# Vision-transformer layer with a routed expert MLP: second expert layer computed token by feature, its rows added to the output by indirect DMA

## The chip, the cores and the metric

The kernel runs on one core of one Trainium2 chip. The metric is the device time in microseconds (us) of one execution. A core has TensorE (PE in the profile: matmuls; PEld is its weight load), VectorE (DVE), ScalarE (ACT), GpSimd (POOL) and SyncE (SP, which here only issues transfers). The engines run beside each other, each in its own program order, and are tied together by semaphores.

## The reference

```python
h = tok(x)                                # 64 images, 96x96x3 -> 36 patches + cls = 37 tokens of 192
h = h + attn(layernorm(h))                # 12 heads of 16, causal, LoRA folded into both weights
h = h + ffn(layernorm(h))

def ffn(x, Wg, W1, b1, W2, b2):           # E = 3 experts, 192 -> 768 -> 192
    scores = softmax(mean(x, axis=1) @ Wg.T)        # one choice for each image
    _, idx = top_k(scores, 1)
    h = gelu(einsum('bth,ehf->betf', x, W1) + b1)
    y = einsum('betf,efh->beth', h, W2) + b2
    w = scores * one_hot(idx[:, 0], E)
    return einsum('beth,be->bth', y, w)             # only the chosen expert counts, scaled by its score
```

The output is (64, 37, 192) in float32, 1.82 MB.

## The kernel before

The 64 images go through embedding and attention in NG = 11 groups of GI = 6 images; a tile is TI = 3 images, which is TT = 111 tokens. The tokens stay in SBUF in `h` (token by feature, 22 tiles). The second layer norm is turned to feature by token and kept for all images in `xs`, in float16 as a high and a low half (three slots of 37 columns an image).

After the last group comes the routing: VectorE finds each image's expert and its place in a sorted list. The list is cut into BLOCKS = 9 blocks of BI = 9 slots (BW = 333 columns), and each block belongs to one expert. All 64 images are copied ("sorted") from `xs` to `x_sorted` (the trace calls it sort_room, L559, L422, L1112): 24 by ScalarE, 24 by VectorE, 16 by GpSimd. Each copy writes to an address that is read from `place_i` into a register (TENSOR_LOAD, L289), in loops of eight. TensorE waits for all of them and meanwhile runs `keep_busy(36)`, matmuls of zeros (L603). Slots that no image takes are zero from a memset of the whole room early in the kernel (L410).

Then the expert layers. `hidden` (L822) makes one of six 128-feature pieces of the hidden layer for a block: 5 matmuls of 333 columns. ScalarE applies Gelu (L567), VectorE splits the result into a float16 high half (L1122) and low half (L1124). `outputs` (L836) is feature by token: for each piece 3 matmuls into y_ps[0] (features 0 to 127) and 2 into y_ps[1] (the other 64, high and low weights in one stationary operand), 333 columns each. `beside(j, ...)` interleaves the six pieces of block j with the six of block j - 1. ScalarE copies each finished block to `y_sorted` with the bias (L573).

After the last block comes the return: for each of 22 tiles the three images are picked out of `y_sorted` by register address (L595 on ACT, L436 on POOL, L1148 on DVE, again with TENSOR_LOAD L289), TensorE turns them to token by feature in float32 (L876, and L877, which also adds the two halves), VectorE adds them times the gate to `h` (L1153), and SP stores the rows (L340). A DVE step of tile u waits for a turn, and picks run at most DEPTH = 6 tiles ahead.

Of the kernel before, what the change touches and what calls it, by code (L numbers as in the profile page):

```python
# [7 lines left out]
F32 = mybir.dt.float32  # L8
# [55 lines left out]
BW = BI * TOK  # L64
BLOCKS = (IMAGES + EXPERTS * (BI - 1)) // BI
ROUND = -(-IMAGES // BI)
W_GROUPS = 8
# [10 lines left out]
def vit_layer(nc, x, tok_w, row_add, pos_rows, w_in, lora_in, w_out, lora_out, v_bias, q_bias, k_bias, k_sel, v_sel,  # L78
              causal, ident32, wg, w1, b1, w2, b2, order, tile_sel, slot_sel, fold, steps, out):
    with ExitStack() as ctx:  # L80
# [3 lines left out]
        def sem(name):  # L84
# [39 lines left out]
        w2a_hl = sb("w2a_hl", [128, 2, EXPERTS * FM * 128], F16)  # L124
        w2b_hl = sb("w2b_hl", [128, EXPERTS * FM * 2 * REST], F16)
        b1_sb = sb("b1_sb", [128, EXPERTS * FM])
        b2_sb = sb("b2_sb", [128, EXPERTS * 2])
        fold_sb = sb("fold_sb", [128, REST])
        order_sb = sb("order_sb", [IMAGES, 2 * IMAGES])
        tile_sel_sb = sb("tile_sel_sb", [IMAGES, TALL])  # L130
        slot_sel_sb = sb("slot_sel_sb", [IMAGES, TT])
        steps_sb = sb("steps_sb", [IMAGES, ROUND + BLOCKS])

# [7 lines left out]
        one32 = sb("one32", [128, 1])  # L141
# [32 lines left out]
        gate_tile = sb("gate_tile", [IMAGES, TALL])  # L174
        gate_tok = sb("gate_tok", [TT, TALL])
        begun = sb("begun", [1, 2, BLOCKS])
        place_i = sb("place_i", [1, IMAGES], I32)
        expert_i = sb("expert_i", [1, BLOCKS], I32)
        hid = [sb(f"hid{i}", [128, BW]) for i in range(2)]
        hid_hl = early[:, 0:2 * FM * BW].bitcast(F16)\  # L180
            .rearrange("p (b k m t) -> p b k m t", b=2, k=2, m=FM)
        y_sorted = staged[:, 0:2 * BLOCKS * BW].rearrange("p (c t) -> p c t", c=2)

        y_tile = [room[:, i * 2 * TT:(i + 1) * 2 * TT].rearrange("p (c t) -> p c t", c=2)
                  for room in prob for i in range(2)]
        DEPTH = len(y_tile)
# [10 lines left out]
        sort_zeroed = sem("sort_zeroed")  # L197
# [49 lines left out]
        gates_spread = sem("gates_spread")  # L247
        gates_ready = sem("gates_ready")
        places_ready = sem("places_ready")
        sorted_dve = sem("sorted_dve")  # L250
        sorted_act = sem("sorted_act")
        sorted_pool = sem("sorted_pool")
        hid_done = sem("hid_done")
        gelu_done = sem("gelu_done")
        hid_high = sem("hid_high")
        hid_low = sem("hid_low")
        y_done = sem("y_done")
        y_copied = sem("y_copied")
        picked_act = sem("picked_act")
        picked_dve = sem("picked_dve")  # L260
        picked_pool = sem("picked_pool")
        y_turned = sem("y_turned")
        out_ready = sem("out_ready")
        stored = sem("stored")
# [9 lines left out]
        ACT_SORTS, DVE_SORTS, POOL_SORTS = (0, 3), (3, 6), (6, IMAGES // 8)  # L274

        W2A = EXPERTS * FM * 128
        w2b_pair = w2b_hl[:].rearrange("p (d k) -> p d k", k=2)
        SPLITS = ((w1_sb, w1_hl[:, 0, :], w1_hl[:, 1, :], EXPERTS * 2 * FFN // W_GROUPS),
                  (w2_sb[:, 0:W2A], w2a_hl[:, 0, :], w2a_hl[:, 1, :], W2A // W_GROUPS),
                  (w2_sb[:, W2A:], w2b_pair[:, :, 0], w2b_pair[:, :, 1], EXPERTS * FM * REST // W_GROUPS))  # L280

# [5 lines left out]
        def places(eng, regs, first):  # L287

            eng.load(regs, place_i[0:1, at(first, len(regs))])  # L289
            return [eng.snap(reg, min_val=0, max_val=(BLOCKS * BI - 1) * TOK) for reg in regs]  # L290

        def experts(eng, regs, j):

            eng.load(regs, expert_i[0:1, at(j, len(regs))])
            return [eng.snap(reg, min_val=0, max_val=EXPERTS - 1) for reg in regs]

        def images_of(t):
            return range(TI * t, min(TI * t + TI, IMAGES))

        def picker(t, k):  # L300

            return ("act", "pool", "act" if t % 3 == 0 else "dve")[k]

        def picked_by(name, t):
            return sum(picker(u, i - TI * u) == name for u in range(t + 1) for i in images_of(u))

        @block.sync
        def _(sp):
# [12 lines left out]
            for dst, src in ((w1_sb, w1), (w2_sb, w2)):  # L321
                sp.dma_start(dst[:], src).then_inc(expert_loaded, 16)
            for g in range(3, NG):
                sp.wait_ge(embedded, (g - 2) * TILES + TILES)
                sp.dma_start(x_sb[g % 2][:], x[g]).then_inc(x_loaded[g % 2], 16)
                if g == 3:
                    for dst, src in ((b1_sb, b1), (b2_sb, b2), (tile_sel_sb, tile_sel), (slot_sel_sb, slot_sel),
                                     (steps_sb, steps), (fold_sb, fold), (wg_sb, wg), (order_sb, order)):
                        sp.dma_start(dst[:], src).then_inc(expert_loaded, 16)

            stores = 0
            for first in range(0, TALL, 2):
                tiles = range(first, first + 2) if first + 2 < TALL else ()
                for group in ((first, 2),) if tiles else ((first, 1), (first + 1, 1)):
                    t, count = group
                    n = len(images_of(t)) * TOK
                    rows = out[t * TT:t * TT + count * n, :].rearrange("(t p) d -> p t d", t=count)
                    sp.wait_ge(out_ready, t + count)
                    for a, b in ((0, n // 16 * 16), (n // 16 * 16, n)):
                        sp.dma_start(rows[a:b], h[a:b, t:t + count, :]).then_inc(stored, 16)  # L340
# [905 lines left out]
```

## Time and profile before

| | us |
|---|---|
| median of 3 runs | 341.53 (338.32 to 341.95) |
| the profiled execution | 342.69 |
| its span in the profile | 340.7 |
| time outside the span | 2.0 |

The span is what the rows of the trace cover; the remaining 2.0 us belong to the execution but have no rows. The three runs lie within 3.6 us.

### The profile page before, as it was taken

To read this page: it belongs to the slowest core of one execution; us is meant where nothing else is said; L and a number is where in the kernel's file an instruction comes from. 1 tells how busy PE (TensorE), PEld (TensorE's weight loads), DVE (VectorE), ACT (ScalarE), POOL (GpSimd) and SP (SyncE) were. 2 spreads that over 40 slices of the span, in tenths; PEclk is the share of its full clock that TensorE was granted. 3 is DMA by queue.
4 is the path that set the end of the run, shared out by engine and by line. 5 is a ranking of instruction groups with operands and counts; after the bars stand their busy time and mean duration, and the time that the engine had idled before them with its cause. 6 is when DMAs were issued, how large, how long until landed. Compare 5 with 4: busy or idle time off the path is not lost.

```text
span 340.7 us, 8879 instructions
## 1 busy us (share of the span) xinstructions
PE 298.4 (88%) x3128; PEld 236.5 (69%) x3129; DVE 219.0 (64%) x569; ACT 142.5 (42%) x342; POOL 99.7 (29%) x165
## 2 busy tenths in 40 slices
PE   6988899998989898989898949879899999999675
PEld 2776778787878787878787847634566666666464
DVE  0143839696969696969788774668655555555254
ACT  1022344546363636354545315225454444444231
POOL 0225324435362718181717150316000000000231
PEclk9659999999999999999999969999999999999955
DMA  7596020202020202020000000000000000000034
GB/s 212 159 421 229 2 82 1 84 1 82 2 84 2 82 2 80 2 83 3 2 2 0 2 3 2 2 0 0 2 1 3 0 2 0 0 0 0 10 93 114
DMA packets 7346, 15.76 MB, mean 46 GB/s; under 512 B 2122, under 2 KB 5132, under 8 KB 7056
## 3 DMA queue, kind: packets, MB, share of 16 engines
q1 hardware_dynamic: 6346, 15.00, 13.0%
q8 instruction: 24, 0.39, 0.5%
q10 hardware_dynamic: 966, 0.28, 0.4%
q14 instruction: 10, 0.08, 0.1%
HBM read 13.46 MB, written 1.82 MB: 45 GB/s over the span
## 4 chain that ended last, share of the span: by engine, by line
PE 49%; DVE 25%; issue 12%; ACT 8%; DMA 2%; ACTq 1%; DVEq 1%; POOL 1%; SPq 0%
PE turn_ps L836 7%; PE score_ps L822 6%; PE work_ps L822 6%; PE att_ps L697 5%; PE work_ps L612 5%; PE att_ps L836 4%; PE work_ps L628 4%; ACT k_x L469 4%; DVE row_max L950 4%; DVE v_bd L940 3%; DVE row_sum L962 3%; PE score_ps L670 3%; PE work_ps L649 3%; DVE xn L912 2%; PE work_ps L621 2%
## 5 line engine op out<-in xcount | busy, mean ns | idle before, releaser
L612 PE MATMUL work_ps<-early 128*111 128x192 f32 x264 | 52.7, 355 | 5.9 <-DVE h L893 3.0
L367 POOL TENSOR_TENSOR prob<-prob,inv_sum 128x444 f32<-128x444 f32 x32 | 29.8, 931 | 82.7 <-DVE inv_sum L967 82.7
L612 PEld LDWEIGHTS work_ps<-early 128*111 128x111 f32 x264 | 46.8, 193 | 8.9 <-DVE h L893 4.6
L474 ACT ACTIVATE prob<-prob 128x444 f32<-128x444 f32 x32 | 18.3, 573 | 74.8 <-DVE prob L955 74.8
L697 PE MATMUL att_ps<-prob_t,v_bd 111*64 111x37 f32 x512 | 21.6, 232 | 13.7 <-ACT prob_t L482 13.6
L436 POOL TENSOR_TENSOR prob<-staged,one 128x74 f32<-128x74 f32 x21 | 6.1, 310 | 92.3 <-DVE staged L1134 81.7
L1122 DVE CAST early<-hid 128x333 f32 (+1 forms) x54 | 18.1, 334 | 23.4 <-ACT hid L567 23.2
L836 PE MATMUL turn_ps<-early,w2a_hl 128*128 128x333 f16 x162 | 31.9, 306 | 0.7 <-ACT staged L573 0.7
L1124 DVE TENSOR_TENSOR early<-hid,early 128x333 f32 (+1 forms) x54 | 27.4, 507 | 7.6 <-DVE early L1122 2.1
L697 PEld LDWEIGHTS att_ps<-prob_t,v_bd 111*64 111x64 f32 x512 | 17.9, 140 | 20.6 <-ACT prob_t L482 19.8
L649 PE MATMUL work_ps<-qkv_hl,xn_room 128*128 128x192 f16 x320 | 30.0, 246 | 0.2 <-DVE v_bd L940 0.2
L931 DVE TENSOR_TENSOR xs<-work_ps,xs 128x222 f16<-128x222 f32 (+1 forms) x22 | 8.6, 389 | 31.8 <-ACT xs L493 31.5
L469 ACT ACTIVATE k_x<-work_ps,k_bias_sb,k_sel_sb 96x222 f32<-96x222 f32 x44 | 19.9, 528 | 18.4 <-PE work_ps L628 18.4
L649 PEld LDWEIGHTS work_ps<-qkv_hl,xn_room 128*128 128x128 f16 x320 | 26.1, 98 | 1.5 <-DVE v_bd L940 0.4
L628 PE MATMUL work_ps<-xn_room,qkv_hl 128*128 128x222 f16 x220 | 26.8, 271 | 0.0
L912 DVE TENSOR_SCALAR xn<-h,mean_var,rstd 111x192 f32<-111x192 f32 x44 | 23.6, 578 | 2.2 <-POOL rstd L360 2.2
L822 PE MATMUL score_ps<-sort_room,w_hl 128*128 (+1 forms) x135 | 23.3, 305 | 1.7 <-issue 1.7
L950 DVE TENSOR_REDUCE row_max<-score_ps 128x12 f32<-128x444 f32 x32 | 19.7, 616 | 7.8 <-PE score_ps L670 7.5
L836 PE MATMUL att_ps<-early,w2b_hl 128*128 128x333 f16 x108 | 24.2, 305 | 0.0
L567 ACT ACTIVATE hid<-work_ps,b_sb 128x333 f32<-128x333 f32 x27 | 14.6, 540 | 22.0 <-PE work_ps L822 21.2
L822 PE MATMUL work_ps<-sort_room,w_hl 128*128 (+1 forms) x135 | 23.3, 305 | 0.0
L628 PEld LDWEIGHTS work_ps<-xn_room,qkv_hl 128*128 128x128 f16 x220 | 21.2, 100 | 2.0 <-issue 0.2
(128 smaller groups left out, 547.6 us busy)
## 6 DMA issues: line engine op xcount, KB each, us to landing
early<-in_x SPq DMA_DIRECT2D x10, 666.0 KB, 4.1
staged<-in_w SPq DMA_DIRECT2D x1, 2304.0 KB
staged<-in_w SPq DMA_DIRECT2D x1, 1728.0 KB
out<-h SPq DMA_DIRECT2D x10, 144.0 KB
early<-in_x SPq DMA_DIRECT2D x2, 333.0 KB, 6.8
early<-in_tok_w SPq DMA_DIRECT2D x2, 288.0 KB, 4.5
early<-in_w_in SPq DMA_DIRECT2D x1, 576.0 KB
out<-h SPq DMA_DIRECT2D x10, 22.5 KB
```

Source lines behind the costliest of these rows:

```text
L367: pool.tensor_tensor(pr, pr, inv_sum[i % 2][:].unsqueeze(2).broadcast_to([128, HEADS, TOK]), ALU.mult).then_inc(prob_ready, 1)
L469: act.activation(k_x[:, c, :, b, :], src, ACT.Identity, bias=k_bias_sb[:, c, b:b + 1], scale=k_sel_sb[:, b:b + 1]).then_inc(k_copied, 1)
L474: act.activation(prob[p][:], prob[p][:], ACT.Exp).then_inc(exp_done, 1)
L612: mm = pe.matmul(work_ps[2][0:TT, t * DIM:(t + 1) * DIM], x_sb[n % 2][:, k, t * TT:(t + 1) * TT], tok_w_sb[:, k, :], start=(k == 0), stop= ...
L628: mm = pe.matmul(work_ps[bank][:, c * GT:(c + 1) * GT], qkv_hl[:, wh, kc, first_col + c * HD:first_col + c * HD + 128], xn_t[:, slot, :, 0 ...
L649: mm = pe.matmul(work_ps[(0, 1, 0)[j]][:, b * DIM:(b + 1) * DIM], xn_room[:, t0:t0 + 128], qkv_hl[:, wh, kc, 2 * DIM:3 * DIM], start=(i == ...
L697: mm = pe.matmul(att_ps[r:r + ODD, col:col + TOK], v_bd[:, im, a, :], prob_t[i % 2][:, a, b, :], start=True, stop=True)
L822: mm = pe.matmul(gelu_ps[m][:, 0:BW], w1_hl[:, wh, at(e * (2 * FFN) + (kc * FFN + m * 128), 128)], x_sorted[:, slot, at(j * BW, BW)], star ...
L836: mm = pe.matmul(y_ps[c][:, 0:BW], w[:, at(e * (FM * 128) + m * 128, 128)], hid_hl[:, par, xh, m, :], start=(m == 0 and i == 0), stop=(m = ...
L912: dve.tensor_scalar(xn[w][:, t, :], h[:, n * TILES + t, :], mean_var[w][:, t, 0:1], rstd[w][:, t:t + 1], ALU.subtract, ALU.mult).then_inc( ...
L950: dve.tensor_reduce(row_max[i % 2][:].rearrange("p (r a) -> p r a", r=RG), s, AX, ALU.max)\
L1124: dve.tensor_tensor(hl, hid[m % 2][:], hh, ALU.subtract).then_inc(hid_low, 1)
```

## The change

- **Second expert layer.** `outputs` now makes token by feature: the stationary operand is 128 columns of the hidden halves (three images, 111 tokens, and what lies behind them), the moving operand is 192 columns of the weights. A block has BT = 3 output tiles, each of 6 pieces by 3 terms; a step is half a tile, nine matmuls. One step follows each `hidden` piece of the next block. The hidden buffer has HW = 350 columns a piece, the last 17 zero. The weights are split in two parts instead of three.
- **Return.** VectorE takes each output tile out of PSUM (`take`: y times gate plus gated bias, into `y_out`), ScalarE makes the gated bias (`gate_bias`). GpSimd then adds the tile's 112 rows of 768 bytes to the output in memory by an indirect DMA with an add, one a tile, 27 in all; each waits for `y_taken` of its tile and for `added` of the one before it. Rows without an image go to 112 spare rows that the output tensor now has at its end. The picks, the turns, the 22 adds on VectorE and the stores behind them are gone.
- **h** is stored to the output by SP during attention, 24 transfers, each group's when its `h2_ready` is reached.
- **Gathering.** Routing now makes, for each of 81 slots, its source image (`source_i`), its rows (`row_i`) and gate. Slots are filled from read addresses in program order. Of blocks 0 and 1 ScalarE, VectorE and GpSimd fill three slots each; all slots of blocks 2 to 8 are GpSimd's, tile by tile between its adds. TensorE waits for one block at a time and runs 8 instead of 36 matmuls of zeros. The loops over blocks are unrolled, and TensorE and ScalarE read all nine experts at once. The memset of the sorting room is gone.

```diff
+HW = BW - TT + 128
+SLOTS = BLOCKS * BI
+STILES = SLOTS // TI
+BT = BI // TI
+SR = 112
...
             for g in range(3, NG):
                 sp.wait_ge(embedded, (g - 2) * TILES + TILES)
                 sp.dma_start(x_sb[g % 2][:], x[g]).then_inc(x_loaded[g % 2], 16)
...
+                if g >= 5:
+                    store(g - 5)
+            for n in range(NG - 5, NG):
+                store(n)
+            sp.wait_ge(h_stored, 16 * stores)
+            sp.wait_ge(added, 16 * STILES)
...
+            def add_rows(t):
+
+                pool.wait_ge(y_taken, t + 1)
+                if t > 0:
+                    pool.wait_ge(added, 16 * t)
+                pool.indirect_dma_start(out[:], bass.IndirectOffsetOnAxis(ap=row_i[:, t:t + 1], axis=0),
+                                        y_out[:, t, :], None, bounds_check=ROWS + SR - 1, oob_is_err=True,
+                                        compute_op=ALU.add).then_inc(added, 16)
+
+            sort(range(2 * OWN, 3 * OWN))
+            sort(range(BI + 2 * OWN, BI + 3 * OWN))
+            for j in range(2, BLOCKS + 2):
+                if j == 3:
+                    pool.wait_ge(rows_ready, 2)
+                    pool.wait_ge(h_stored, 16 * H_STORES)
+                for q in range(BT):
+                    if j < BLOCKS:
+                        sort(range(j * BI + q * TI, j * BI + (q + 1) * TI))
+                    if j >= 3:
+                        add_rows((j - 3) * BT + q)
+            for t in range((BLOCKS - 1) * BT, STILES):
+                add_rows(t)
...
+            def gate_bias(t, e):
+                if t >= 3:
+                    act.wait_ge(y_taken, t - 2)
+                act.activation(gated_b2[t % 3][:], b2_sb[:, at(e * DIM, DIM)], ACT.Copy, scale=gate_row[:, t:t + 1])\
+                    .then_inc(bias_gated, 1)
...
-            keep_busy(36)
+            keep_busy(8)
...
+            def outputs(j, e, step):
+
+                t, half = j * BT + step // 2, step % 2
+                if half == 0 and t >= 2:
+                    pe.wait_ge(y_taken, t - 1)
+                for m in range(half * FM // 2, (half + 1) * FM // 2):
+                    pe.wait_ge(hid_low, j * FM + m + 1)
+                    for i, (xh, wh) in enumerate(((0, 0), (0, 1), (1, 0))):
+                        first = (((j % 2) * 2 + xh) * FM + m) * HW + step // 2 * TT
+                        mm = pe.matmul(y_ps[t % 2][:, 0:DIM], hid_flat[:, first:first + 128],
+                                       w2_hl[:, wh, at((e * FM + m) * DIM, DIM)],
+                                       start=(m == 0 and i == 0), stop=(m == FM - 1 and i == 2))
+                if half == 1:
+                    mm.then_inc(y_done, 1)
...
+            for j in range(BLOCKS + 1):
+                if j < 2:
+                    pe.wait_ge(sorted_act, OWN * (j + 1))
+                    pe.wait_ge(sorted_dve, OWN * (j + 1))
+                    pe.wait_ge(sorted_pool, OWN * (j + 1))
+                elif j < BLOCKS:
+                    pe.wait_ge(sorted_pool, 2 * OWN + BI * (j - 1))
                 for m in range(FM):
-                    hidden(j, e1, m, False)
-                    outputs(j - 1, e0, par, m, first)
+                    if j < BLOCKS:
+                        hidden(j, e[j], m)
+                    if j > 0:
+                        outputs(j - 1, e[j - 1], m)
...
+            def take(t):
+
+                dve.wait_ge(y_done, t + 1)
+                dve.wait_ge(bias_gated, t + 1)
+                dve.scalar_tensor_tensor(out=y_out[:, t, :], in0=y_ps[t % 2][0:SR, 0:DIM], scalar=gate_y[:, t:t + 1],
+                                         in1=gated_b2[t % 3][:], op0=ALU.mult, op1=ALU.add).then_inc(y_taken, 1)
+
+            dve.wait_ge(rows_ready, 3)
+            for j in range(BLOCKS):
                 for m in range(FM):
+                    if m == 0 and j >= 2:
+                        take((j - 1) * BT - 1)
+                    half(j, m)
+                    if j > 0 and m in (2, 4):
+                        take((j - 1) * BT + m // 2 - 1)
+            for t in range((BLOCKS - 1) * BT - 1, STILES):
+                take(t)
```

GpSimd's order before, from the end of attention to the return (`prob` is the room for the picked images, `staged` holds `y_sorted`, ISA is register arithmetic):

```order
L420 UNCONDITIONAL_BRANCH [waits xt_high1,xt_low1,sort_zeroed,places_ready]
L420 ISA
L289 TENSOR_LOAD place_i
L290 ISA
L422 ISA
L422 TENSOR_TENSOR sort_room<-xs,one 128x3x37
```

and now, where the first adds stand (`staged` is the room of `y_out`):

```order
L296 TENSOR_LOAD source_i [waits h_stored,rows_ready]
L297 ISA
L432 TENSOR_TENSOR sort_room<-xs,one 128x3x37
L432 ISA
L432 TENSOR_TENSOR sort_room<-xs,one 128x3x37
L432 ISA
L432 TENSOR_TENSOR sort_room<-xs,one 128x3x37
L441 DMA out<-staged,row_i 2480x192 [waits y_taken]
L296 TENSOR_LOAD source_i
L297 ISA
```

Every three slots of blocks 3 to 8 stand ahead of an indirect DMA, and behind those of the tiles before it.

TensorE's order for one piece before, in the middle of the expert layers:

```order
L822 MATMUL work_ps<-sort_room,w_hl 128x333
L836 ISA [waits hid_low]
L836 MATMUL turn_ps<-early,w2a_hl 128x333 x2
L836 ISA
L836 MATMUL turn_ps<-early,w2a_hl 128x333
L836 REGISTER_ALU
L836 MATMUL att_ps<-early,w2b_hl 128x333 x2
```

and now:

```order
L846 MATMUL turn_ps<-w_hl,early 128x192 x9
L832 ISA
L832 MATMUL work_ps<-sort_room,w_hl 128x333 x2
L832 ISA
L832 MATMUL work_ps<-sort_room,w_hl 128x333
```

Nine matmuls of 192 columns stand where five of 333 did.

## Rows read from the trace of the kernel before

**Rows 1.** The page: busy time of the engines, and the chain by engine.

```profile
span 340.7 us, 8879 instructions
PE 298.4 (88%) x3128; PEld 236.5 (69%) x3129; DVE 219.0 (64%) x569; ACT 142.5 (42%) x342; POOL 99.7 (29%) x165
PE 49%; DVE 25%; issue 12%; ACT 8%; DMA 2%; ACTq 1%; DVEq 1%; POOL 1%; SPq 0%
```

**Rows 2.** Busy time by stretch: PE, PEld, DVE, ACT, POOL; PEclk, DMA share, GB/s.

```profile
262.00:290.00 28.00, 28.00 (x198) 18.67 (x198) 16.00 (x39) 13.68 (x27) 0.00 (x0) 1.00 0.00 1
317.00:340.70 23.70, 14.54 (x72) 12.77 (x70) 10.69 (x37) 6.26 (x30) 6.12 (x21) 0.61 0.30 78
```

**Rows 3.** The chain by line from 317 us on.

```profile
by line: issue 43.3%; ACT prob L595 9.9%; ACTq L289 8.3%; PE score_ps L876 4.6%; PE score_ps L877 3.7%; ACTq L290 3.0%; ACTq L595 2.6%; DVE staged L1134 2.4%; PE att_ps L836 1.8%; PE turn_ps L836 1.8%; DVE h L1153 1.7%; PE work_ps L877 1.3%
```

**Rows 4.** Timeline from routing to the first block: start, duration, engine, work.

```profile
228.13 0.23 DVE L1079 TENSOR_SCALAR gate_tile<-tile_sel_sb,gate 64x22 f32<-64x22 f32 x1
230.03 0.20 DVE L1101 CAST place_i<-turn_ps 1x64 int32<-1x64 f32 x1
239.76 2.30 PE L822 MATMUL score_ps<-sort_room,w_hl 128*128 128x333 f16 x15 [1.74 <-issue]
```

**Rows 5.** Timeline of the expert layers, and its end.

```profile
244.73 0.59 PE L836 MATMUL turn_ps<-early,w2a_hl 128*128 128x333 f16 x3
249.71 0.88 PE L822 MATMUL work_ps<-sort_room,w_hl 128*128 128x333 f16 x5
251.66 0.51 DVE L1124 TENSOR_TENSOR early<-hid,early 128x333 f16<-128x333 f32 x1
257.66 0.59 PE L836 MATMUL turn_ps<-early,w2a_hl 128*128 128x333 f16 x3
259.08 0.59 PE L836 MATMUL turn_ps<-early,w2a_hl 128*128 128x333 f16 x3
313.36 0.60 PE L836 MATMUL turn_ps<-early,w2a_hl 128*128 128x333 f16 x3 [0.67 <-ACT staged L573]
317.35 0.45 PE L836 MATMUL att_ps<-early,w2b_hl 128*128 128x333 f16 x2
```

**Rows 6.** Attention: a run of 192-column matmuls, and one of them (min/median/max ns).

```profile
102.55 1.82 PE L649 MATMUL work_ps<-qkv_hl,xn_room 128*128 128x192 f16 x20
L649 PE MATMUL work_ps<-qkv_hl,xn_room x320: 243/246/257, 33.0 to 211.7; 128*128 128x192 f16 x160
```

**Rows 7.** Durations of VectorE's and ScalarE's work in the expert layers and return.

```profile
L1122 DVE CAST early<-hid x54: 325/336/340, 241.4 to 312.8; 128x333 f32 x42, 128x333 f16<-128x333 f32 x12
L1124 DVE TENSOR_TENSOR early<-hid,early x54: 504/507/510, 241.7 to 313.3; 128x333 f32 x42, 128x333 f16<-128x333 f32 x12
L567 ACT ACTIVATE hid<-work_ps,b_sb x27: 539/540/542, 243.2 to 312.1; 128x333 f32<-128x333 f32 x27
L1153 DVE SCALAR_TENSOR_TENSOR h<-score_ps,gate_tok,h x12: 401/405/419, 320.8 to 336.9; 111x192 f32<-111x192 f32 x12
```

**Rows 8.** VectorE and GpSimd in SBUF at the same time.

```profile
L912 DVE TENSOR_SCALAR xn<-h,mean_var,rstd x44: 364/372/1387, 18.5 to 223.6; 111x192 f32<-111x192 f32 x44
93.75 1.31 POOL L381 COPY xn_room<-xn_room 128x1332 f16<-128x1332 f16 x1
93.79 1.67 DVE L912 TENSOR_SCALAR xn<-h,mean_var,rstd 111x192 f32<-111x192 f32 x2
L1112 DVE COPY sort_room<-xs x24: 199/406/414, 231.8 to 238.1; - x24
L422 POOL TENSOR_TENSOR sort_room<-xs,one x16: 368/375/379, 231.7 to 236.6; 128x111 f16 x16
```

**Rows 9.** Transfers: issue of the stores, landing of the loads, SP's end.

```profile
L340 SPq DMA_DIRECT2D out<-h x24: 317/386/1464, 322.4 to 339.0; - x24
DMA to landing us min/median/max: 3.9/4.1/5.8
L80 SPq COMPARE_BRANCH  x1: 33/33/33, 340.3 to 340.3; - x1
```

More of the change, by code:

```diff
@@ L285, in vit_layer, with sources, experts @@
         TURN2_BANK = [2] * (NG - 2) + [1, 0]
[L287 to L294, printed above, removed]
-            return [eng.snap(reg, min_val=0, max_val=EXPERTS - 1) for reg in regs]
[L297 to L305, printed above, removed]
+        def sources(eng, regs, first):
+            eng.load(regs, source_i[0:1, first:first + len(regs)])
+            return [eng.snap(reg, min_val=0, max_val=(IMAGES - 1) * TOK) for reg in regs]
+        def experts(eng, regs, first):
+            eng.load(regs, expert_i[0:1, first:first + len(regs)])
+            return [eng.snap(reg, min_val=0, max_val=EXPERTS - 1) for reg in regs]
         @block.sync
@@ L326, in _ @@
                 if g == 3:
-                    for dst, src in ((b1_sb, b1), (b2_sb, b2), (tile_sel_sb, tile_sel), (slot_sel_sb, slot_sel),
-                                     (steps_sb, steps), (fold_sb, fold), (wg_sb, wg), (order_sb, order)):
+                    for dst, src in ((b1_sb, b1), (b2_sb, b2), (row_index_sb, row_index), (row_sel_sb, row_sel),
+                                     (spare_row_sb, spare_row), (steps_sb, steps), (wg_sb, wg), (order_sb, order)):
                         sp.dma_start(dst[:], src).then_inc(expert_loaded, 16)
[L331 to L340, printed above, removed]
-                        stores += 1
-            sp.wait_ge(stored, 16 * stores)
+                if g >= 5:
[4 more added lines that the diff above has]
+            sp.wait_ge(added, 16 * STILES)
         @block.gpsimd
@@ L856, in _ @@
-            e = experts(pe, expert_regs, 0)
-            for m in range(FM):
-                hidden(0, e[0], m, True)
-            beside(1, e[0], e[1], 0, True)
-            beside(2, e[1], e[2], 1)
-            with pe.Fori(0, (BLOCKS - 3) // 2) as b:
-                j = b * 2 + 3
-                e = experts(pe, expert_regs, j - 1)
-                beside(j, e[0], e[1], 0)
-                beside(j + 1, e[1], e[2], 1)
-            e = experts(pe, expert_regs, BLOCKS - 3)
-            for m in range(FM):
-                outputs(BLOCKS - 1, e[2], (BLOCKS - 1) % 2, m, False)
@@ L1078, in _ @@
             dve.wait_ge(expert_loaded, 16 * EXPERT_LOADS)
-            then(dve.tensor_scalar(gate_tile[:], tile_sel_sb[:], gate[:], None, ALU.mult))
             dve.wait_ge(ranked, 1)
@@ L1096, in _ @@
+            dve.tensor_scalar(taken[:, 0, :], steps_sb[:, ROUND + BLOCKS:], place[:], None, ALU.is_equal)\
+                .then_inc(taken_ready, 1)
             for k in range(2):
-                then(dve.tensor_scalar(begun[:, k, :], steps_sb[0:1, ROUND:], start[0:1, k + 1:k + 2], None,
-                                       ALU.is_ge))
-            dve.tensor_tensor(expert_i[:], begun[:, 0, :], begun[:, 1, :], ALU.add).then_inc(places_ready, 1)
-            dve.wait_ge(gates_spread, 1)
-            dve.tensor_copy(place_i[:], turn_ps[0:1, 0:IMAGES]).then_inc(places_ready, 1)
```

347 lines of the change are left out of this document (148 added, 199 removed).

## The prediction

> **What bounds the kernel now.** I read the page, then busy time by stretch, then the chain in the last stretch, then timelines at the two joints of the expert stage. By busy time the kernel belongs to TensorE, 88% of the span [rows 1], but the stages differ. In the middle of the expert layers TensorE is busy for 28.00 of 28.00 us at the full granted clock, 1.00, the 2.4 GHz level, with GpSimd idle and VectorE busy for 16.00 [rows 2]. From 317.0 to 340.7 us it is busy for 14.5 of 23.7 at a granted clock of 0.61, and the chain there is "issue" for 43%, with single matmul lines under 5% [rows 2, 3]: the return is a relay of register loads, picks, turns and adds. Between routing and the first block `place_i` is there at 230.23, the sorting copies run from 231.7 to 238.3 with VectorE's the last, and TensorE starts at 239.76 [rows 4, 8]. So three pieces follow the attention: 9.5 us of waiting for the sort, 78 us of expert matmuls, 23 us of return. The change touches all three.
>
> **Attention.** SP gets 24 stores; those before went out with a median of 0.39 us of issue each [rows 9], and SP otherwise waits there for the embedding. A store is queued behind an x load only when its rows are long ready, and the next x load has two groups of room. The weight split loses one instruction of three on ScalarE and GpSimd, and GpSimd loses a memset ahead of a wait. I take nothing for all this: the engines that would gain are not the ones that the group's chain waits for. If the cover were gone, it is some tenths of a us a group, of either sign, at most 2 us.
>
> **To the first block.** Taken off VectorE's routing row: gate_tile, 0.23 us [rows 4]. Added: `taken` over 81 columns, which I price like it, a little more; `begun` and `expert_i` now stand between it and the conversion. Sources come about 0.3 us later, at 230.5. Before, the first copies began 1.4 to 1.6 us after `place_i` [rows 4, 8]; with the same delay they begin at 232.1. A block now needs three copies an engine. VectorE took 0.406 a copy beside GpSimd's 0.375 [rows 8], so block 0 is there after 1.2 us, at 233.3. TensorE started 1.43 us after the last copy because its experts were read behind that wait; now they are read ahead of it. I take its start T0 at 233.6, against 239.76: **6.2 us earlier**. Bounds: 4.7 (the old reading delay stays on the path) to 7.
>
> **The expert layers.** Ten matmuls of 333 columns took 1.42 us (257.66 to 259.08), 0.142 each; eight blocks of 60 from 244.73 to 313.36 took 8.58 each [rows 5]. A run of 20 matmuls of 192 columns took 1.82 us with the last one at 0.246 for its whole passage, so (1.82 - 0.246) / 19 = 0.083 each [rows 6]. `hidden` keeps 30 x 0.142 = 4.27 us a block; `outputs` goes from 30 x 0.142 = 4.27 to 54 x 0.083 = 4.47. A block is 8.74 instead of 8.58, since the loop's stalls (0.04 to 0.1 a block) mostly go. T0 + 4.3 (block 0 alone) + 8 x 8.74 + 4.47 (last outputs) + 0.5 for starts = T0 + 79.2 = **E = 312.8**, against 317.8 before [rows 5]. Bounds of the pitch: 0.080 to 0.100 (the weight loads at their own length, were they not hidden), 311.5 to 321. VectorE has 6 x (0.336 + 0.507) + 3 x 0.41 [rows 7] = 6.3 us in 8.74, ScalarE 6 x 0.54 and three short ones, under 5: both inside.
>
> **The return.** What goes is everything from 317.8 to 340.3, when SP sees the last store [rows 5, 9]. What comes is 27 adds in memory in single file. Tile 0 of a block is finished after two steps of the next block; VectorE takes it behind the half of piece 2, and a half ends 1.6 us after its `hidden` piece (250.59 to 252.17 [rows 5]). First take: T0 + 4.3 + 2 x 1.46 + 0.71 + 1.6 + 0.45 = 243.6, so the first add goes out at 243.8. From there each add waits for the one before. Call the full circle of one, from issue to the next issue, **a**. Two limits hold. By single file, the end is 243.8 + 27 a. By TensorE, tile 21 is taken at E - 7.5 and six adds follow, the end is E - 7.5 + 6 a; both meet at a = 2.9, the pace of the tiles (8.74 / 3 = 2.91).
>
> **What a is.** No indirect DMA, no DMA of GpSimd and no accumulating one is in the trace. From below: SP's last store issue starts at 339.0 and SP goes on at 340.3 [rows 9], 1.3 us for a few plain rows; with the handling of the semaphore 1.5. From above: a plain load of 666 KB lands in 4.1 us [rows 9]; 86 KB is less data but is 112 rows read, added and written, with descriptors made by GpSimd. The middle of 1.5 and 4.1 is 2.8, and I add 0.3 because VectorE and GpSimd hold each other up here: VectorE's norm rose from 0.372 to 1.387 us where GpSimd's 1.31 us copy ran (93.75 and 93.79), and its sort copy from 0.199 to 0.406 [rows 8]. That gives a = 3.1, nearer to the load than to the store, as two memory accesses and a row list speak for it. GpSimd's other work for a tile, a register load and three copies of 0.375, lies inside the circle of the add before. It is also what TensorE waits for, since the copies of block j stand behind adds of block j - 3. Block 8's last copies stand behind add 16, at 243.8 + 17 x 3.1 = 296.5, TensorE wants them at T0 + 4.8 + 7 x 8.74 = 299.6: just in time.
>
> **The sum.** Single file decides: 243.8 + 27 x 3.1 = 327.5, plus 0.4 to the span's end as before (340.3 to 340.7) = 327.9, plus 2.0 outside it = 329.9 for the profiled execution. That one was 342.69 where the median was 341.53; less the same 1.2 it is 328.7. I forecast **329 us**, 3.7% less. So of 11 us to gain at the front and in the tail of TensorE, the adds take back most.
>
> **A rule against it.** VectorE spends 0.336 + 0.507 us for each 1.42 us piece [rows 5, 7], and beside GpSimd one of the two waited [rows 8]. The Trainium skill, page "SBUF — State Buffer", section "SBUF: two separate sides", says that a DMA issued from GpSimd has its descriptors written by GpSimd's cores, and that those are locked out of the shared port while VectorE runs a copy in a two-port mode; a DMA of some 620 ns took 3100. By that rule, the trace agreeing as to the lock (0.372 to 1.387) and showing no DMA of GpSimd, it is the second rival. The same skill's page "DMA: Bandwidth & Descriptors", section "Anatomy of one DMA — SWDGE (gpsimd) path", fits 2.0 us plus bytes over 436 GB/s, 2.2 here; an estimate by it ends at 312.8 - 7.5 + 13.2 = 318.5, 320 us in the median.
>
> **Rivals.**
> 1. *TensorE decides*: a is under 2.9. At 2.2 the end is 318.5, at 2.8 322.1: 320 to 323 us. For: the smallest store is only 1.5. Against: nothing here gathers rows, adds in memory, or shares GpSimd. Chance 0.25.
> 2. *Slower: the adds' single file outlasts the return it replaces.* Point of decision: 243.8 + 27 a = 340.3, a = 3.57. If each add also waits out a pair of VectorE's operations, 0.84 us, a = 3.9 and the end is 349.1: 350 us. At 4.1 it is 356. TensorE then stalls too, on copies behind adds. For: the lock in rows 8, VectorE busy for 57% of the stage [rows 2], memory read before it is written. Against: only one of VectorE's two operations is a plain copy. Chance 0.27.
> 3. *VectorE becomes the bound*: four operations a tile each lose 0.375 to GpSimd's copies: 2.1 + 1.5 = 3.6 us a tile for 2.91. E moves by up to 24 x 0.7 = 17 and with the adds inside it ends near 333 to 337. In rows 8 the loss is 0.2 a copy, which would give 2.7 and fit. Chance 0.08.
> 4. *The early blocks are not early*: first copies or nine register reads take as long as the old sort. The 6.2 us shrink to 1 or 2, all is shifted: 333. Chance 0.05.
>
> The forecast as told, a of 2.9 to 3.5: 0.35 (323 to 339 us).
>
> **How the numbers follow.** The measurement can tell about 1% from no change, 338.1 to 344.9 us. Faster by more: rival 1, nearly all of the forecast (to a = 3.43), rivals 3 and 4 mostly: 0.66. Slower by more: rival 2 beyond a = 3.7, 0.26. Between: 0.08. The range goes from rival 1 at a = 2.0 (319) to rival 2 at a = 3.9 (350). The forecast's own is 323 to 339.
>
> **What would show it.** In the trace of the changed kernel: TensorE's first `hidden` (L832) at 233 to 234.5; nine L846 matmuls in 0.75 us; block pace 8.7 us; VectorE's L1120 and L1122 under 0.45 and 0.6; L441's issues 3.1 us apart from 244 us to the end, with SP waiting some 15 us for `added` after TensorE's last matmul; attention ending where it did. The prediction is wrong first of all in a: at 2.9 the tail after TensorE is 10 us, at 3.9 TensorE has gaps before blocks 6 to 8 and the tail is over 30.

## The result: slower, with the profile after

The changed kernel took 362.04 us (median of 4 runs, 361.77 to 364.23) where the kernel before took 341.12 (338.32 to 341.95) beside it: a ratio of 1.064, 95% interval 1.059 to 1.069. Forecast were 329 us and a range that ended at 350. The profiled execution took 361.77 us, with a span of 359.9.

The page's busy time and chain by engine, which answer to [rows 1]:

```profile
span 359.9 us, 8607 instructions
PE 286.7 (80%) x3252; PEld 238.0 (66%) x3252; DVE 218.9 (61%) x545; ACT 133.8 (37%) x288; POOL 151.3 (42%) x215
PE 33%; DVE 25%; DMA 19%; issue 11%; ACT 7%; POOLq 2%; POOL 1%; DVEq 1%; SPq 0%; ACTq 0%
L441 POOL DMA_INDIRECT out<-staged,row_i x27 | 40.8, 1513 | 57.9 <-DMA out<-staged,row_i 36.3
```

A transfer now stands in the chain with 19% of the span, where it had 2% [rows 1], and TensorE's share fell from 49% to 33%. The last row names it: GpSimd, before the 27 adds of L441, was idle for 57.9 us, and 36.3 of these ended when the add before had landed. The profile puts the other 21.6 us, before nine adds, down to VectorE's take. That is right for 5.4 us, before the first add; the other eight tiles had been taken 2 us or more before their add went out, so these waits too ended with the landing. Busy time by stretch (PE, PEld, DVE, ACT, POOL, then PEclk, DMA share, GB/s), which answers to [rows 2]:

```profile
240.00:262.00 22.00, 22.00 (x214) 18.64 (x214) 16.94 (x39) 11.37 (x24) 11.80 (x17) 1.00 0.17 18
262.00:290.00 28.00, 21.25 (x187) 16.80 (x185) 16.04 (x36) 9.73 (x21) 17.71 (x28) 0.94 0.22 23
290.00:317.00 27.00, 22.48 (x183) 17.49 (x182) 13.06 (x31) 9.12 (x19) 15.80 (x25) 0.87 0.20 21
317.00:340.00 23.00, 11.96 (x125) 10.20 (x122) 7.22 (x18) 4.21 (x9) 9.06 (x6) 0.80 0.19 20
340.00:359.90 19.90, 0.00 (x0) 0.00 (x0) 0.00 (x0) 0.00 (x0) 5.86 (x4) 0.50 0.22 22
```

From 240 to 262 us the expert layers run as forecast, TensorE without a gap. From 262 on it has gaps, 6.8 of 28.0 us, and the granted clock sinks with them, 1.00, 0.94, 0.87; in the stretch from 317, in which the matmuls end at 329, it is 0.80. In the last 19.9 us no matmul runs at all. In none of these stretches do the transfers move more than 23 GB/s, at a DMA share of 0.17 to 0.22: the sixteen DMA engines as a whole are far from full. The joint ahead of the first block and TensorE's last matmuls, by the timeline (start, duration), which answer to [rows 4, 5]:

```profile
229.10 0.22 DVE L1091 CAST source_i<-turn_ps 1x81 int32<-1x81 f32 x1
231.90 2.30 PE L832 MATMUL score_ps<-sort_room,w_hl 128*128 128x333 f16 x15
...
243.77 0.91 PE L846 MATMUL turn_ps<-w_hl,early 128*128 x9
244.51 0.87 PE L832 MATMUL work_ps<-sort_room,w_hl 128*128 128x333 f16 x5
245.22 0.91 PE L846 MATMUL turn_ps<-w_hl,early 128*128 x9
...
327.31 1.65 PE L846 MATMUL turn_ps<-w_hl,early 128*128 x18
```

TensorE starts 7.9 us earlier (231.90 for 239.76), a pair of pieces takes 1.45 us (243.77 to 245.22), six of them 8.7 a block. But its last matmul ends at 329, against 317.8 before. Its waits, and one of them in the timeline:

```profile
PE score_ps L832 <- POOL sort_room L432: 11.3, 5, 3.7
```

```profile
276.92 1.57 PE L832 MATMUL score_ps<-sort_room,w_hl 128*128 128x333 f16 x5 [3.67 <-POOL sort_room L432]
```

Before blocks 4 to 8 it waits for GpSimd's copies, 11.3 us in all. The five matmuls behind this wait took 1.57 us, where they take 0.87 without one. The timeline of GpSimd shows why the copies are late, first in the middle and then at the end (in brackets the idle time before an instruction and what ended it):

```profile
265.71 1.50 POOL L441 DMA_INDIRECT out<-staged,row_i  x1 [1.61 <-DMA out<-staged,row_i]
266.71 1.63 POOL L432 TENSOR_TENSOR sort_room<-xs,one 128x111 f16<-128x111 f16 x3
269.94 1.50 POOL L441 DMA_INDIRECT out<-staged,row_i  x1 [1.60 <-DMA out<-staged,row_i]
270.95 1.63 POOL L432 TENSOR_TENSOR sort_room<-xs,one 128x111 f16<-128x111 f16 x3
274.24 1.50 POOL L441 DMA_INDIRECT out<-staged,row_i  x1 [1.66 <-DMA out<-staged,row_i]
...
342.63 1.46 POOL L441 DMA_INDIRECT out<-staged,row_i  x1 [2.75 <-DMA out<-staged,row_i]
346.76 1.47 POOL L441 DMA_INDIRECT out<-staged,row_i  x1 [2.67 <-DMA out<-staged,row_i]
350.95 1.46 POOL L441 DMA_INDIRECT out<-staged,row_i  x1 [2.72 <-DMA out<-staged,row_i]
355.18 1.47 POOL L441 DMA_INDIRECT out<-staged,row_i  x1 [2.77 <-DMA out<-staged,row_i]
```

The adds are 4.2 us apart in both places. With three copies between them (265.71, 269.94, 274.24) as without (342.63 to 355.18), with VectorE at work as without: the pace comes from neither. Over all 26 intervals it is never under 4.1 nor over 4.5 us: the file does not break once. What makes it up is seen in the adds' own row and in the chain at the end:

```profile
L441 POOL DMA_INDIRECT out<-staged,row_i x27: 1462/1501/1700, 243.9 to 355.2; - x27
DMA to landing us min/median/max: 3.3/3.4/3.6
```

```profile
346.76 3.34 DMA out<-staged,row_i
350.10 0.02 issue
350.12 0.02 POOLq L440
350.14 0.04 issue
350.19 0.03 POOLq L441
350.21 0.73 issue
350.95 3.38 DMA out<-staged,row_i
```

From the start of the instruction to its landing are 3.34 us, 1.46 of them on GpSimd; from there to the next instruction 0.85 us, mostly 0.73 of "issue" behind the satisfied wait. That is a circle of 4.2 us. Over all 27, from the first at 243.93 to the last at 355.18, it is 111.25 / 26 = 4.28.

### The profile page after: what moved, and what is told of

It reads as the page before. It is cut to its first block, busy times and chain, and to the rows that moved or that the text cites. A ratio compares the mean times of both kernels' runs of the same rounds, so it can differ in the third digit from the quotient of the medians.

```text
span 359.9 us, 8607 instructions
## 1 busy us (share of the span) xinstructions
PE 286.7 (80%) x3252; PEld 238.0 (66%) x3252; DVE 218.9 (61%) x545; ACT 133.8 (37%) x288; POOL 151.3 (42%) x215
## 3 DMA queue, kind: packets, MB, share of 16 engines
q1 hardware_dynamic: 6362, 15.24, 12.9%
## 4 chain that ended last, share of the span: by engine, by line
PE 33%; DVE 25%; DMA 19%; issue 11%; ACT 7%; POOLq 2%; POOL 1%; DVEq 1%; SPq 0%; ACTq 0%
DMA out<-staged,row_i 17%; PE att_ps L706 5%; PE work_ps L621 4%; PE work_ps L637 4%; ACT k_x L487 4%; DVE row_max L940 4%; DVE v_bd L930 3%; DVE row_sum L952 3%; PE score_ps L679 3%; PE turn_ps L846 3%; PE work_ps L658 3%; PE att_ps L846 2%; DVE xn L902 2%; PE work_ps L630 2%; DMA early<-in_x 2%
## 5 line engine op out<-in xcount | busy, mean ns | idle before, releaser
L441 POOL DMA_INDIRECT out<-staged,row_i x27 | 40.8, 1513 | 57.9 <-DMA out<-staged,row_i 36.3
L1120 DVE CAST early<-hid 128x333 f16<-128x333 f32 x54 | 22.1, 409 | 32.1 <-ACT hid L584 31.8
L432 POOL TENSOR_TENSOR sort_room<-xs,one 128x111 f16<-128x111 f16 x69 | 35.3, 766 | 8.4 <-issue 8.1
L832 PE MATMUL score_ps<-sort_room,w_hl 128*128 128x333 f16 x135 | 25.9, 330 | 11.3 <-POOL sort_room L432 11.3
L706 PE MATMUL att_ps<-prob_t,v_bd 111*64 111x37 f32 x512 | 21.6, 232 | 13.7 <-ACT prob_t L500 13.6
L706 PEld LDWEIGHTS att_ps<-prob_t,v_bd 111*64 111x64 f32 x512 | 17.9, 140 | 20.6 <-ACT prob_t L500 19.8
L1122 DVE TENSOR_TENSOR early<-hid,early 128x333 f16<-128x333 f32 x54 | 28.5, 528 | 1.9
L846 PE MATMUL turn_ps<-w_hl,early 128*128 x252 | 27.4, 256 | 0.6 <-DVE early L1122 0.6
L487 ACT ACTIVATE k_x<-work_ps,k_bias_sb,k_sel_sb 96x222 f32<-96x222 f32 x44 | 19.9, 528 | 19.2 <-PE work_ps L637 19.2
L584 ACT ACTIVATE hid<-score_ps,b_sb 128x333 f32<-128x333 f32 x27 | 14.4, 539 | 33.4 <-PE score_ps L832 28.2
L846 PEld LDWEIGHTS turn_ps<-w_hl,early 128*128 128x128 f16 x252 | 22.3, 102 | 4.4 <-issue 1.2
L832 PEld LDWEIGHTS score_ps<-sort_room,w_hl 128*128 x135 | 13.4, 105 | 17.6 <-issue 12.8
```

The lines of the kernel that those rows point to most:

```text
L432: pool.tensor_tensor(x_sorted[:, :, to * TOK:(to + 1) * TOK], xs[:, :, at(start_at, TOK)], one[:].unsqueeze(2).broadcast_to([128, 3, TOK]) ...
L441: pool.indirect_dma_start(out[:], bass.IndirectOffsetOnAxis(ap=row_i[:, t:t + 1], axis=0), y_out[:, t, :], None, bounds_check=ROWS + SR - ...
L487: act.activation(k_x[:, c, :, b, :], src, ACT.Identity, bias=k_bias_sb[:, c, b:b + 1], scale=k_sel_sb[:, b:b + 1]).then_inc(k_copied, 1)
L706: mm = pe.matmul(att_ps[r:r + ODD, col:col + TOK], v_bd[:, im, a, :], prob_t[i % 2][:, a, b, :], start=True, stop=True)
L832: mm = pe.matmul(gelu_ps[m][:, 0:BW], w1_hl[:, wh, at(e * (2 * FFN) + (kc * FFN + m * 128), 128)], x_sorted[:, slot, j * BW:(j + 1) * BW], ...
L846: mm = pe.matmul(y_ps[t % 2][:, 0:DIM], hid_flat[:, first:first + 128], w2_hl[:, wh, at((e * FM + m) * DIM, DIM)], start=(m == 0 and i == ...
```

## Experiments: what the single file costs, and what is in the circle

**No file.** Each tile is added to a scratch tensor of its own, so that no add waits for another. The rows of each add and their sizes are the same; the expert layer's part is missing from the output.

```diff
-                if t > 0:
-                    pool.wait_ge(added, 16 * t)
-                pool.indirect_dma_start(out[:], ...
+                if t >= 27:
+                    pool.wait_ge(added_to[t % 27], 16 * (t // 27))
+                pool.indirect_dma_start(rooms[t % 27][:], ...
```

> The changed kernel, but each of the 27 adds goes to a scratch tensor of its own, so none waits for another; the expert layer's part is therefore left out of the output. Theory (the file of adds, one round trip of 4.2 us after the other, sets the time): the adds follow the tiles at 2.9 us, TensorE is never held up and ends near 311 us, the whole takes 315 to 319 us. Rival 1 (GpSimd's own work for a tile, 1.5 us of descriptors, 1.6 us of copies and the gaps between them, is the limit): adds 3.8 us apart while there are copies, then 1.5 to 2, whole 328 to 334 us. Rival 2 (VectorE holds up the writing of descriptors): each DMA_INDIRECT rises well over 1.5 us once they come without waits, whole over 335 us.

Measured: 320.79 us (median of 2), a ratio of 0.943 (0.934 to 0.952) to the kernel before. 41 of 362 us are the file's. The time is 1.8 us above the range of the theory and 7 under that of the nearer rival. Its row,

```profile
L443 POOL DMA_INDIRECT room<-staged,row_i x27: 1464/1566/1735, 243.4 to 314.4; - x27
DMA to landing us min/median/max: 3.3/3.4/3.7
```

and by the timeline:

```profile
310.89 1.47 POOL L443 DMA_INDIRECT room<-staged,row_i  x1 [0.30 <-DVE staged L1130]
312.67 1.46 POOL L443 DMA_INDIRECT room<-staged,row_i  x1 [0.30 <-issue]
314.44 1.47 POOL L443 DMA_INDIRECT room<-staged,row_i  x1 [0.30 <-issue]
```

The landing is what it was, 3.4 us, but the adds overlap: at the end they go out 1.77 us apart, as fast as GpSimd issues them. TensorE's last matmul starts at 309.93 where the kernel after had 327.31, and no wait of TensorE for a copy is left. So the adds are not dear in themselves; waiting for each is. That rules out GpSimd's own work as what sets the time of the changed kernel: 27 x 1.77 = 48 us fit beside 78 us of matmuls. With the copies, though, it is nearly full, as busy time by stretch shows (the fifth number is GpSimd's):

```profile
262.00:290.00 28.00, 28.00 (x273) 23.72 (x270) 23.75 (x50) 14.23 (x29) 26.52 (x38) 1.00 0.28 30
```

It works 26.5 of 28 us beside a TensorE without a gap.

**Two files.** The same with two scratch tensors in turn (`t % 2`, and `if t >= 2`); again the expert layer's part is missing from the output.

> The changed kernel, but the adds go in turn to two scratch tensors, each add waits for the last but one; the expert layer's part is left out of the output. Theory: two round trips run side by side, 2.1 us an add is below the tiles' 2.9, so it is as fast as without any file, within 2 us: 316 to 321 us. Rival 1 (GpSimd's own work): same as the kernel without waits, 328 to 334. If the memory or the queue serves adds one at a time whatever the program waits for: adds stay 3.4 us or more apart, 335 us or more.

Measured: 323.36 us (one run), 2.4 above the theory's range. It is 2.6 more than with no file, and 1.2 of these lie ahead of the adds: the first block started at 232.62 for 231.40. Two adds in flight nearly suffice: GpSimd waited for a landing twice, 1.8 us in all. The last add starts at 316.87, the last matmul at 311.13. A circle of 4.2 us for two tiles is 2.1 a tile, under the tiles' pace of 2.9.

**A plain indirect write in the same file.** It overwrites rows instead of adding to them, so attention's part of these rows is lost.

```diff
-                                        ..., oob_is_err=True,
-                                        compute_op=ALU.add).then_inc(added, 16)
+                                        ..., oob_is_err=True).then_inc(added, 16)
```

> The changed kernel, but the indirect DMA writes the rows instead of adding them, same file, same rows; the attention's part is therefore lost from the output. If reading and adding in memory is most of the round trip: 3.4 us to landing falls to 2.0 to 2.4, the file goes at 2.9 to 3.2, 322 to 333 us. If it is descriptors and completion, whatever the operation: landing 3.1 to 3.4, 352 to 362 us.

Measured: 337.74 us (one run), which is between the two expectations, nearer to the first. Its row,

```profile
L441 POOL DMA_INDIRECT out<-staged,row_i x27: 953/980/1205, 240.2 to 332.0; - x27
DMA to landing us min/median/max: 2.4/2.5/4.2
```

and by the timeline:

```profile
328.71 0.95 POOL L441 DMA_INDIRECT out<-staged,row_i  x1 [2.37 <-DMA out<-staged,row_i]
332.02 0.96 POOL L441 DMA_INDIRECT out<-staged,row_i  x1 [2.35 <-DMA out<-staged,row_i]
```

The circle is 3.32 us at the end; over all 27, with some landings of up to 4.2 us, it is (332.02 - 240.20) / 26 = 3.53. Adding in memory costs 0.9 us of 4.2: 0.5 on GpSimd (1.46 to 0.95) and 0.4 in the transfer. A file of indirect writes without any addition would already pace the kernel, since 3.32 is over 2.9. Of the 24.3 us by which this run is faster than the changed kernel, 3.7 are an earlier first add (240.20 for 243.93): routing picked its experts 3.8 us earlier in this execution, and so the circles account for about 20.

**Copies one block earlier.** GpSimd's copies of block j now stand behind adds of block j - 4, not j - 3. Does TensorE's stalling set the end, or only suffer?

```diff
-            for j in range(2, BLOCKS + 2):
-                if j == 3:
+            for j in range(2, BLOCKS + 3):
+                if j == 4:
...
-                    if j >= 3:
-                        add_rows((j - 3) * BT + q)
+                    if j >= 4:
+                        add_rows((j - 4) * BT + q)
```

> The changed kernel, but GpSimd copies a block one earlier, so that the copies of a block stand behind the adds of the block four before instead of three. TensorE gets 8.7 us more slack. Theory (only the file sets the end): TensorE's last matmul comes 8 to 12 us earlier, the first add stays at 244 to 245, the whole stays within 1.5 us of 362. Rival (TensorE's stalls behind the copies lengthen the kernel): 350 to 355 us.

Measured: 359.42 us (one run), 2.6 under the changed kernel where the theory allowed 1.5. TensorE's waits for copies and its last matmuls:

```profile
PE score_ps L832 <- POOL sort_room L432: 4.6, 2, 3.9
```

```profile
314.43 1.65 PE L846 MATMUL turn_ps<-w_hl,early 128*128 x18
```

Its last matmul starts 12.9 us earlier. Of these 2.7 are not the edit's, since the first block began at 229.23 for 231.90 in this execution; 10.2 are. The adds run from 241.9 to 352.9, 111.0 us for 111.25. TensorE's lost time was a consequence, and winning it back gained little more than the 2.0 us by which the first add was earlier, and those 2.0 came from the earlier start.

**Half the rows in each add.** Of every tile only rows 0 to 55 are added, and the expert part of the others is left out (`row_i[0:SR // 2, t:t + 1]`, `y_out[0:SR // 2, t, :]`).

> The changed kernel with only the first 56 of the 112 rows of every tile added, in the same single file; the other rows' expert part is left out. Descriptors by the row: the instruction on GpSimd falls from 1.50 us towards 0.75 to 1.0 and the landing from 3.4 to some 2.9, the circle from 4.25 to 3.2 to 3.5, the end 330 to 342 us. A fixed cost of each add with little by the row: circle 3.9 to 4.2 us, end 352 to 361 us.

Measured: 353.32 us (one run). Its row,

```profile
L441 POOL DMA_INDIRECT out<-staged,row_i x27: 1437/1452/1684, 241.3 to 346.9; - x27
DMA to landing us min/median/max: 2.9/3.1/3.8
```

and by the timeline:

```profile
327.05 1.44 POOL L441 DMA_INDIRECT out<-staged,row_i  x1 [2.42 <-DMA out<-staged,row_i]
...
346.90 1.44 POOL L441 DMA_INDIRECT out<-staged,row_i  x1 [2.48 <-DMA out<-staged,row_i]
```

Half the rows save 0.02 us on GpSimd and some 0.25 of the circle, 3.97 (327.05 to 346.90 in five) for 4.2. At that rate, an estimate from two sizes, 3.7 of the 4.2 us would be left with hardly a row. Nearly all of the circle is a fixed cost, paid 27 times. Of the 8.7 us by which this run is faster than the changed kernel, 2.7 are its earlier first add (241.26 for 243.93) and the other 6 are the shorter circle.

**What wasn't tried.** The direct test, adds to the one output tensor with several in flight, would let two of them write the same spare rows with nothing in the program to order them. With spare rows of its own for every tile no two adds would meet, but since the row lists are known only at run time, nothing in the program would show it. It was not run. The scratch tensors stand in for it, and so it is not shown that adds in flight to one tensor go as fast as adds to several.

## Experiments: the same layer without adds in memory

The layer's layout and the early front are kept, and the file is taken out in another way. h is stored to a scratch tensor during attention; an indirect gather, with up to four in flight, adds a tile's h rows to the gated bias in SBUF; VectorE adds the expert's result in place; SP stores each of 81 slots to a row number that it reads from a register. Every slot owns its rows of the output, which has spare rows behind its end for each slot without an image, so no store waits for another. From block 2 on ScalarE makes three of the nine copies of each block, GpSimd six.

```diff
+                pool.indirect_dma_start(y_out[:, t, :], None, h_room[:],
+                                        bass.IndirectOffsetOnAxis(ap=row_i[:, t:t + 1], axis=0),
+                                        bounds_check=ROWS + SR - 1, oob_is_err=True,
+                                        compute_op=ALU.add).then_inc(gathered[t % IN_FLIGHT], 16)
...
+                    for k in range(TI):
+                        sp.dma_start(out[at(dests[q * TI + k], TOK), :], y_out[k * TOK:(k + 1) * TOK, t, :])\
+                            .then_inc(stored, 16)
```

> The second expert layer stays token by feature and the slots stay gathered block by block, but nothing is added to the output in memory. h goes to a scratch tensor during attention; GpSimd fetches the h rows of each tile by an indirect gather that adds them to the gated bias in SBUF, up to four of them open at once and none waiting for another tile's; VectorE adds the expert's result in place; SP stores every slot with a plain transfer to a row number read from a register. ScalarE copies three of the nine slots of every block, GpSimd six. If the cost of the change is the single file of adds to the output, TensorE's last matmul ends at 311 to 315, a take, a plain store of some 4 us and the end follow, and the time is 317 to 323 us. If the work of GpSimd is what costs (27 gathers of 1.5 us and 60 copies of 0.5 us in 75 us), its transfers come late again and TensorE waits for copies: 328 to 340 us.

Measured: 360.79 us (median of 4), ratio 1.061 (1.052 to 1.070): both expectations missed. The compute was as the first had it, but for an earlier start (228.86): TensorE ended at 310.4. Its last matmuls, busy time by stretch, and SP's row:

```profile
308.71 1.65 PE L864 MATMUL turn_ps<-w_hl,early 128*128 x18
```

```profile
290.00:317.00 27.00, 20.35 (x205) 17.28 (x203) 12.93 (x32) 7.64 (x16) 8.13 (x6) 0.94 0.22 41
317.00:340.00 23.00, 0.00 (x0) 0.00 (x0) 0.00 (x0) 0.00 (x0) 0.00 (x0) 0.50 0.07 23
```

```profile
L363 SPq DMA_DIRECT2D out<-staged x81: 225/1099/2042, 240.5 to 349.0; - x81
```

After TensorE's end 45 us of stores follow at 23 GB/s with a DMA share of 0.07, about one of 16 engines (0.0625). The 81 stores take (349.0 - 240.5) / 80 = 1.36 us each: 28 KB that, by this share, pass one engine. The stores of h, here and before, are cut at a multiple of 16 rows; these 37 rows were not.

**The same, each store cut into 32 and 5 rows.**

```diff
-                        sp.dma_start(out[at(dests[q * TI + k], TOK), :], y_out[k * TOK:(k + 1) * TOK, t, :])\
-                            .then_inc(stored, 16)
+                        for a, b in ((0, TOK // 16 * 16), (TOK // 16 * 16, TOK)):
+                            sp.dma_start(out[at(dests[q * TI + k], TOK), :][a:b],
+                                         y_out[k * TOK + a:k * TOK + b, t, :]).then_inc(stored, 16)
```

> As the kernel before it, but each slot's 37 rows leave in two transfers, of 32 and of 5 rows. There the compute ended at 309 us and the 81 stores of 37 rows went out at 22 to 23 GB/s, one after the other, to 354 us. If a transfer whose rows aren't a multiple of 16 runs on one of the 16 DMA engines, the split spreads the 32 rows and leaves five packets on one: the stores keep pace with the blocks and the time is 314 to 320 us. If the queue of SP carries one small transfer at a time at some 1.2 us whatever its shape, 162 of them take longer than 81: 380 us or more. If each transfer costs SP 0.3 to 0.45 us to issue, 162 of them take 49 to 73 us beside the 70 us of the blocks, and the end stays at 314 to 325 us.

Measured: 342.58 us (median of 10), ratio 1.005 (1.000 to 1.009), the kernel before's time within what can be told. None of the three expectations held. SP's row:

```profile
L364 SPq DMA_DIRECT2D out<-staged x162: 266/314/567, 243.4 to 339.3; - x162
```

Twice the transfers took 96 us instead of 108. Now it is SP's own work, as the next run bears out, (339.3 - 243.4) / 161 = 0.60 us a transfer; the instruction has 0.31 of that. The third expectation named this term, but counted only the instruction.

**The same, two of three 5-row transfers of a tile from ScalarE's queue.**

```diff
+            def store_rest(t):
...
+                act.wait_ge(y_taken, t + 1)
+                for k in range(TI - 1):
+                    act.dma_start(out[at(dests[k], TOK), :][TOK // 16 * 16:],
+                                  y_out[k * TOK + TOK // 16 * 16:(k + 1) * TOK, t, :]).then_inc(stored_act, 16)
```

> As the kernel before it, but ScalarE's queue takes two of the three 5-row transfers of each tile. There TensorE's last matmul ended at 312.3 us and SP, at 0.59 us for each of 162 transfers, was busy until 340 us. If SP's issuing is what set that end, its 108 transfers now take 64 us beside the 70 us of the blocks, the last tile's go out within 3 us of its take, and the time is 316 to 322 us, some 6 per cent under the kernel before the change. If the DMA engines behind both queues are the limit, at the 28 GB/s seen in that tail, nothing changes: 340 us. If ScalarE, at 37 us of work in 72 us, can't issue 54 transfers beside it, the GELUs come late and TensorE's last matmul slips to 320 us or more: 325 to 335 us.

Measured: 327.27 us (median of 4), ratio **0.964** (0.957 to 0.970): faster than both kernels, 35 us under the changed one. Its last matmuls and both queues:

```profile
315.21 1.65 PE L886 MATMUL turn_ps<-w_hl,early 128*128 x18
```

```profile
L366 SPq DMA_DIRECT2D out<-staged x108: 263/314/1328, 243.3 to 322.8; - x108
L622 ACTq DMA_DIRECT2D out<-staged x54: 267/402/528, 243.5 to 321.2; - x54
```

It lies in the range of the third expectation (325 to 335), 5 us above the first (316 to 322), and both causes are seen. SP's issuing did set the end before, and the DMA engines did not, since the time fell. ScalarE pays for its share: TensorE ended at 316.9 for 312.3, though the third expected 320 or more. And SP still issues stores until 322.8, 5.5 us after the last take (317.3), where 3 were expected. The front and the layout are worth having; the return by single file spoiled them.

## Why the prediction was wrong, step by step

**The step that failed is the size of a**, the full circle of one add. Forecast 3.1 us, in bounds of 1.5 to 4.1; measured 4.28 on average and 4.2 undisturbed, above the upper bound. With the measured value the prediction's own sum holds: 243.8 + 27 x 4.28 = 359.4, plus 0.4, plus 2.0 outside the span, less 1.2 is 360.6 us for a measured 362.0. Of the miss of 33 us, 32 are 27 x 1.18. The mechanism of the sum, adds in single file, was right; its one decisive term was mis-sized.

**How a came out too small.** I took the middle of 1.5 (a plain store's end, 1.3 us [rows 9], and 0.2 for the semaphore) and 4.1 (a plain load's landing), plus 0.3 for VectorE and GpSimd holding each other up. The load stood for the upper end because 86 KB is less than 666 KB. The half-row run shows that bytes say little here: half of them save 0.25 us. What a measured was 3.4 us to landing and 0.85 from there to the next instruction, where I had put 0.2; the 0.3 for VectorE measured 0.04. The load's 4.1 was thus no upper bound but, by chance, nearly the price. A cost that decides by itself (a break-even of 3.57 inside bounds of 1.5 to 4.1) was taken at its middle, where the distance to the rows on either side said little.

**The rivals.** Rival 2, the file outlasting the return, is what happened, with its place, its break-even and its consequence (TensorE stalling on copies behind adds: 11.3 us in five waits). Its price was too low (350), and so was the range's end, and the reason given for it isn't borne out. It had each add wait out VectorE's pairs. The adds after 329 us, with VectorE idle, took 1.46 to 1.47 us on GpSimd and were as far apart as those in the middle, whose 1.50 shows what VectorE takes: 0.04 us. The rule of the Trainium skill, page "SBUF — State Buffer", section "SBUF: two separate sides", told the right direction for the time by a mechanism that this trace hardly shows; the longest DMA_INDIRECT was 1.70 us, not a multiple of 1.46. The fit of the Trainium skill's page "DMA: Bandwidth & Descriptors", section "Anatomy of one DMA — SWDGE (gpsimd) path", gave 2.2 us for this size, an estimate; the landing here took 3.4 us. Rival 1 was right of TensorE alone: freed of the file the kernel takes 320.8 and 323.4 us, where it said 320 to 323. There the last adds went out 1.77 us apart. Rivals 3 and 4 did not occur.

**The steps that held.** The front: forecast 6.2 us earlier (233.6), measured 7.9 (231.90); `source_i` was there at 229.3, 1.2 us before the 230.5 expected, since the routing's scores came 1.1 us earlier in this execution. Counted from the scores (226.64 and 225.52), the front gained 6.7 us for 6.2: the copies took less of the path. Attention: 24 stores of a median 0.43 us changed nothing that shows; TensorE's waits there are the same to 0.1 us. That it ended 1.1 us earlier is not explained; in the plain-write run it ended 3.8 us earlier still. The block pace: nine `outputs` matmuls in 0.74 us and 8.7 a block, as forecast. First add: 243.8 forecast, 243.93 measured, which is luck. The first block was 1.7 us earlier than forecast, and from there to the first add it took 12.0 us for 10.2; 1.0 of these lies between the end of the take (242.94) and the add, the same wake-up that was missing from a. TensorE's end: T0 + 79.2 would be 311.1; it was 329.0, and of these 17.9 us 11.3 are waits for copies, the rest for the greater part matmuls at the lower granted clock of the gapped stretches (an estimate: 0.06 of 28 us and 0.13 of 27 us are 5). Without the file it was 311.6, 80.2 us after its first block began. VectorE's L1120 had a mean of 0.409 and L1122 of 0.528 us, under the limits given.

**Where the time went.** From the spans, 340.7 to 359.9: the first block starts 7.9 us earlier, the stretch from there to TensorE's last matmul is 19.1 us longer (97.1 for 78.0, of which 1.2 was forecast), and from that matmul to the end 30.9 us of adds stand where the old return took 22.9. -7.9 + 19.1 + 8.0 = 19.2. The end was set by the file all along; TensorE only followed it.

## What to carry to other kernels

Transfers that must wait for each other are priced by their circle (issue, landing, wake-up), which here hardly changed when their rows were halved; compare the circle with the pace at which work arrives, before anything else. If it is longer, give each transfer its own destination or its own ordering so that two are in flight, and put sums into SBUF rather than memory; then look at the next queue, since a register-addressed store cost SP 0.60 us of its own. When a transfer's price is unknown and its break-even lies inside the bounds, no middle of distant rows decides it: don't scale a row down by bytes, and count the wake-up. Here the load's row whole gives 356 us (the prediction's own figure for 4.1), and with a wake-up of 0.85 added 379 for a measured 362; both say slower.

## What the runs showed of the hardware

- An indirect add of 112 rows of 768 bytes from GpSimd: 1.50 us on the engine, 3.4 to landing, 4.2 from one to the next when chained, 1.77 when not. The plain indirect write: 0.98, 2.5 and 3.32. With 56 rows, the add: 1.45, 3.1 and 3.97.
- The indirect gathers that add h rows in SBUF, up to four in flight: a median of 5.8 us to landing, 1.50 of it on GpSimd.
- A store of 37 rows went at 23 GB/s, on about one engine's share (0.07 of 16). Cut into 32 and 5, the limit moved to the issuing queue, 0.60 us a transfer with a row number from a register, of which the instruction is 0.31.
- GpSimd's copies, a median of 0.375 us before [rows 8], had a mean of 0.766 in the changed kernel, where an issue's descriptors and three copies overlap in the records; between two adds three of them took 1.63 us.
- The granted clock fell to 0.50, the 1.2 GHz level, once TensorE had gone idle at the end, and averaged 0.94 and 0.87 over stretches of 28 and 27 us in which it had gaps of 6.8 and 4.5 us; where it worked without a gap it was 1.00.
